# Rotary attention in a fused block: the rotation's sums go to GpSimd, the norms to ScalarE, and the queues are ordered anew

## The chip, the cores and the metric

The kernel runs on the 8 cores of one Trainium2 chip. Each core works on one sequence of the batch, 512 tokens of 128 numbers, with the same program and all of the weights; the cores don't talk to each other. A core has five engines with a queue each: PE (TensorE, matmuls into PSUM), VectorE (DVE in the trace), ScalarE (ACT), GpSimd (POOL) and SyncE (SP), which issues most of the transfers. The metric is device time in microseconds (us) of the slowest core.

## The reference

Layer norms stand in front of four blocks, each added to the stream `x`. Everything is float32.

```python
x = x + _L0_attn_ref(_layernorm(x), ...)   # two gated long convolutions, as transforms
x = x + _L0_ffn_ref(_layernorm(x), ...)    # two layers: local rotary attention, then gated feed-forward
x = x + _L1_attn_ref(_layernorm(x), ...)   # causal attention, one head
x = x + _L1_ffn_ref(_layernorm(x), ...)    # 8 experts, the best 2 of them by gate
```

The change lies in the attention of the second block, which runs twice (DEPTH = 2), with 8 heads of 64 and windows of 64 tokens:

```python
def l2norm(t):
    return t / jnp.clip(jnp.linalg.norm(t, axis=-1, keepdims=True), 1e-12)
...
q, k, v = jnp.split(h @ wqkv, 3, axis=-1)
q = l2norm(q) * qs
k = l2norm(k) * ksc
q, k = rotary_xpos(q, k)        # q * cos * scale + rotate_half(q) * sin * scale, k the same with 1 / scale
o = local_attention(q, k, v)    # softmax(8 q k^T + mask) v over the window and the one before it
x = x + o @ wo
```

The norm is one number for each token and head, so it commutes with the rotation.

## The kernel before, in words

The 512 tokens are four tiles `t` of 128 (the partitions). Within a tile the keys (`n` = 1) and queries (`n` = 0) are half tiles of 128 x 512 (8 heads of 64). Layer norms and the feed-forward go by pairs of tiles.

The attention of one tile is a set of small stages, each of which has a part on one or more engines:

- `qkv` (PE) projects q, k and v; `sq` (ScalarE, L862) writes the squares of q or k from PSUM to SBUF; `vc` copies v.
- `ssq` (VectorE, L1132 and L1134) sums the squares of each head into `ss` plane 0, then clamps them at 1e-24 into plane 1.
- `rope` (VectorE, four instructions through the helper at L1000): two products of swapped halves with the sine table into `t2`, a product with the cosine table in place in PSUM, and their sum into `t1`. The middle and the last wait for the ones before.
- `rn` (GpSimd, L1385) raises the clamped sums to the power -0.5, into plane 2 of `ss`; `kr` (GpSimd, L1391) multiplies the rotated keys by it. The rotated queries are not multiplied: their norm comes in later.
- `qkt` (PE transposes, ScalarE copies) makes `kT` and `qT`; `sim` (PE) computes the scores of two groups of four heads on top of the mask.
- `mx` (VectorE, L1168 and the helper) takes the negated maximum of each head's scores, `peak`, and multiplies it by the query norm, `nm`. `ex` (ScalarE, L899) computes the exponential of each head's 128x128 block with `nm` as bias and the query norm as scale, both read from SBUF.
- `pt` transposes the probabilities, `av` multiplies them by v with a column of ones, `nrm` (VectorE) divides, `ot` transposes, `wo` projects and adds to `y`.

Then come `sh` (token shift and its statistics), `fl` (its layer norm), `fT`, `w1` (with a gelu on ScalarE) and `w2`. `split` cuts weights into a high part (ScalarE) and a low part (GpSimd, L1349). `warm` units are four dummy matmuls each that only keep PE busy; there are 34 of them. `rope0` builds layer 0's cosine and sine tables on GpSimd (L1338).

Some names in the trace are those of memory that is used again: `pack_filters` and `t` are the rotated half tiles `t1`, `pack_dft` and `t` the products `t2`, `arena` holds keys and values, `spectra` the probabilities.

The order is written out by hand: `PROGRAM` holds one list of stage names for each of the four engines, and the nth occurrence of a stage on an engine is its nth key in `KEYS_OF`. For PE a digit behind the dot names the PSUM bank. Each stage waits on semaphores for what it reads and for the buffers that it writes, and each engine works through its list in order. ScalarE loads a table set whenever the next function needs another one (`load_set`).

## Time and profile before

| | us |
|---|---|
| timed runs, median of 3 (lowest to highest) | 189.01 (188.89 to 189.67) |
| the profiled execution's own time | 190.32 |
| its span, slowest core (all cores: 185.5 to 187.9) | 187.9 |
| busy: PE / VectorE / ScalarE / GpSimd | 165.0 / 139.0 / 107.5 / 67.5 |

The page describes the slowest core. Its busy times are of the whole span, its first part digits of 40 slices, and the chain of waits is followed back from the last instruction. A line number is that of the call that issued the instruction; all of VectorE's two-operand instructions go through one helper and so have line L1000. A PE that is busy may hold dummy matmuls (L517).

### The profile page before, as it was taken

The page shows a single profiled execution, that of the slowest core. Times are in us where ns is not written, and L with a number is a line of the kernel's source. Part 1 is how long each engine was busy: PE and PEld are TensorE (multiplying, and loading weights), DVE is VectorE, ACT ScalarE, POOL GpSimd, SP SyncE. Part 2 cuts the span into 40 slices and gives each one's busy share as a digit, 9 for nine tenths or more (in the row PEclk, how much of TensorE's full clock was granted, in tenths as well). Part 3 has the DMA queues.
Part 4 walks back from the last instruction along what each step waited for, and adds up shares of the span by engine and source line. Part 5 has one row for each costly group of instructions (what it writes and reads, how often), then busy time and mean ns, then how long its engine had stood idle before and what let it go on. Part 6 is the DMA issues. An engine that isn't in the chain of part 4 may idle for free.

```text
span 187.5 us, 4271 instructions; the slowest of 8 cores (185.5 to 187.9 us)
## 1 busy us (share of the span) xinstructions
PE 165.0 (88%) x1524; PEld 142.0 (76%) x1524; DVE 139.0 (74%) x456; ACT 107.5 (57%) x243; POOL 67.5 (36%) x66
## 2 busy tenths in 40 slices
PE   6799865998889797698999988797999699999995
PEld 6697764877657585696886857676988599799995
DVE  2734657589999988467999999967567955978363
ACT  2132640295499594873587949499337836845450
POOL 0200991149774808801735658332012110010000
PEclk9999997599999999999999999999999999999999
DMA  5999997022200100000010130100000000000100
GB/s 115 254 315 306 320 339 273 0 57 62 55 2 3 28 3 2 0 3 0 16 46 0 34 85 3 30 0 3 0 3 0 0 0 5 0 0 0 33 0 28
DMA packets 3814, 11.38 MB, mean 61 GB/s; under 512 B 465, under 2 KB 1746, under 8 KB 3410
## 3 DMA queue, kind: packets, MB, share of 16 engines
q1 hardware_dynamic: 3376, 10.79, 19.8%
q10 hardware_dynamic: 418, 0.33, 0.6%
q8 instruction: 12, 0.20, 0.4%
q14 instruction: 8, 0.07, 0.1%
HBM read 8.99 MB, written 0.26 MB: 49 GB/s over the span
## 4 chain that ended last, share of the span: by engine, by line
PE 43%; DVE 41%; issue 7%; ACT 3%; POOL 2%; DMA 2%; DVEq 0%; ACTq 0%; POOLq 0%
PE ps L791 8%; DVE ps L1000 7%; DVE t L1000 6%; DVE ss L1132 5%; DVE peak L1168 4%; PE ps L497 3%; PE ps L686 3%; DVE pack_dft L1000 3%; PE ps L494 3%; PE ps L495 3%; PE ps L723 2%; DVE arena L1000 2%; DMA x<-in_x 2%; PE ps L517 2%; DVE pack_filters L1000 2%
## 5 line engine op out<-in xcount | busy, mean ns | idle before, releaser
L1385 POOL TENSOR_TENSOR ss<-ss,neg_half 128x8 f32<-128x8 f32 x16 | 26.1, 1639 | 20.4 <-DVE ss L1134 20.3
L517 PE MATMUL ps<-still 128*128 128x256 f32 x136 | 23.7, 324 | 1.5 <-DVE qT L993 1.5
L899 ACT ACTIVATE spectra<-ps,nm,ss 128x128 f32<-128x128 f32 x64 | 23.4, 476 | 2.2 <-DVE nm L1000 2.2
L517 PEld LDWEIGHTS ps<-still 128*128 128x128 f32 x136 | 20.7, 222 | 2.1 <-DVE qT L993 1.5
L1354 POOL TENSOR_TENSOR rs<-rs,neg_half 128x2 f32<-128x2 f32 x8 | 5.7, 715 | 37.2 <-DVE rs L1000 37.1
L977 ACT ACTIVATE pack_experts<-ps,pack_experts 128x256 f32<-128x256 f32 x32 | 12.7, 475 | 9.8 <-PE ps L497 8.2
L791 PE MATMUL ps<-pack_experts 128*128 128x128 f32 x128 | 16.0, 277 | 0.0
L791 PEld LDWEIGHTS ps<-pack_experts 128*128 128x128 f32 x128 | 15.0, 192 | 0.1
L1132 DVE TENSOR_REDUCE ss<-sq 128x8 f32<-128x512 f32 x16 | 10.9, 680 | 1.8 <-ACT sq L862 1.7
L862 ACT ACTIVATE sq<-ps 128x512 f32<-128x512 f32 x16 | 9.7, 613 | 4.3 <-PE ps L490 4.2
L657 PE MATMUL ps<-pack_permute,spectra 128*128 128x128 f32 x64 | 9.9, 279 | 2.3 <-ACT spectra L899 2.2
L1323 DVE SCALAR_TENSOR_TENSOR x<-ps,lg,x 128x128 f32<-128x128 f32 x32 | 9.7, 345 | 2.3 <-PE ps L791 2.1
L487 PE MATMUL ps<-wqkv_hi,hT_hi 128*128 128x512 f32 x24 | 10.9, 452 | 0.4 <-ACT hT_hi L849 0.4
L1168 DVE TENSOR_REDUCE peak<-ps 128x4 f32<-128x512 f32 x16 | 10.9, 684 | 0.0
L490 PE MATMUL ps<-wqkv_hi,hT_lo 128*128 128x512 f32 x24 | 10.2, 427 | 0.5 <-DVE hT_lo L1000 0.4
L812 ACT ACT_TABLE_LOAD x7 | 9.0, 1283 | 2.5 <-issue 2.4
L657 PEld LDWEIGHTS ps<-pack_permute,spectra 128*128 128x128 f32 x64 | 7.1, 141 | 4.2 <-ACT spectra L899 3.9
L909 ACT COPY pT<-ps 128x512 f32<-128x512 f32 x16 | 9.5, 624 | 0.9 <-PE ps L657 0.9
L880 ACT COPY arena<-ps 128x512 f32<-128x512 f32 x8 | 4.8, 600 | 9.0 <-PE ps L625 9.0
L488 PE MATMUL ps<-wqkv_lo,hT_hi 128*128 128x512 f32 x24 | 9.9, 413 | 0.0
L671 PE MATMUL ps<-vskew,pT 128*64 128x65 f32 x128 | 9.1, 224 | 0.8 <-issue 0.7
L671 PEld LDWEIGHTS ps<-vskew,pT 128*64 128x64 f32 x128 | 8.1, 137 | 2.3 <-issue 2.1
(213 smaller groups left out, 466.5 us busy)
## 6 DMA issues: line engine op xcount, KB each, us to landing
pack_experts<-in_experts SPq DMA_DIRECT2D x1, 2120.0 KB, 27.0
vskew<-arena SPq DMA_DIRECT2D x14, 130.0 KB, 2.3
pack_attn<-in_attn SPq DMA_DIRECT2D x1, 1280.0 KB, 15.4
pack_ffn<-in_ffn SPq DMA_DIRECT2D x2, 601.0 KB, 19.2
pack_attn<-in_attn SPq DMA_DIRECT2D x1, 1152.0 KB, 19.9
pack_filters<-in_filters SPq DMA_DIRECT2D x1, 768.0 KB, 8.1
pack_dft<-in_dft SPq DMA_DIRECT2D x1, 704.0 KB, 10.1
pack_rope<-in_rope SPq DMA_DIRECT2D x1, 640.0 KB, 11.5
```

The source lines that it names most:

```text
L487: mm(o, acts[0], weights[0], start=True, stop=False)
L490: return mm(o, acts[1], weights[0], start=False, stop=True)
L517: last = mm(o[:, 0:CP], still[:, 0:P], still[:, 0:CP], start=True, stop=True)
L657: last = tr(o[:, j * P:(j + 1) * P], src[:, par, j, :], ident)
L671: last = mm(o[q, j * (DH + 1):(j + 1) * (DH + 1)], weights[:, par, j, q], values[:, t, 2 * j + par, :], start=True, stop=True)
L791: last = mm(o[:, n * D:(n + 1) * D], eh[ring("exA", key, 4)][:, c, n * P:(n + 1) * P], w["e_w2"][:, e, c, :], start=c == 0, stop=c == EH / ...
L899: last = activation(pr[g][:, par, j, :], o[:, j * FRAME:(j + 1) * FRAME], ACT.Exp, bias=nm[:, g, par, j:j + 1], scale=ss[:, ring("sim", (l ...
L977: activation(eh[ring("exA", key, 4)][:, c, :], bank(stage, key, "h")[:, c * CP:(c + 1) * CP], ACT.Relu, bias=w["e_b1"][:, e, c:c + 1]).the ...
L1000: return v.tensor_tensor(o, i0, i1, op)
L1132: v.reduce_sum(ss[:, g4, 0, of_heads], sq[:, of_heads, :], AX).then_inc(sem["ss"], 1)
L1168: v.tensor_reduce(peak[:, g, par, :], bank("sim", (l, t), par).rearrange("p (j k) -> p j k", k=FRAME), AX, ALU.max, negate=True).then_inc( ...
L1385: g_.tensor_tensor(ss[:, g4, 2, of_heads], ss[:, g4, 1, of_heads], neg_half[:, 0:HEADS], ALU.pow).then_inc(sem["rnorm"], 1)
```

## The change

`rope` on VectorE ends after the cosine product, which now goes to `t1` in SBUF; a new stage `rsum` on GpSimd adds `t2` to it. `kr` runs for queries too, so `nm` and the scale of the exponential fall away, and `peak` is the bias. The norm's inverse root is computed on ScalarE by three activations on 128x8 (Relu with a bias of -1e-24, Ln with a bias of 1e-24, Exp with scale -0.5), the first two of which do what the clamp did; GpSimd's pow and VectorE's clamp are gone. ScalarE's table set is the one with both logarithm and exponential. PSUM banks of q and k are free once the products are done. All four lists of `PROGRAM` are new.

```diff
-    "ssq": QK_TILES, "rope": QK_TILES, "rn": QK_TILES, "kr": TILES, "qkt": QK_TILES, "sim": TILES, "mx": HALVES, "ex": HALVES, "pt": HALVES,
+    "ssq": QK_TILES, "rope": QK_TILES, "rsum": QK_TILES, "rn": QK_TILES, "kr": QK_TILES, "qkt": QK_TILES, "sim": TILES, "mx": HALVES, "ex": HALVES, "pt": HALVES,
...
-        hyT sd spec masks cvB split split split split split spec split split split cvB xT sq sq vc xT sq split split
-        sq vc qkt vc sq qkt split qkt qkt sq ex ex pt pt ex ex sq pt pt vc qkt qkt split split sq ot ot qkt ex ex pt
...
+        hyT sd spec masks cvB split split split split split spec split split split cvB split split split xT sq sq xT
+        vc rn sq rn vc sq sq qkt qkt rn rn vc sq ex ex qkt qkt pt pt sq rn rn ex ex sq qkt qkt pt split pt split rn
...
@@ -278,7 +279,7 @@
     if (stage, key) == ("cvB", (0,)):
         return [("inner", "cvZ_sb", 1), ("outer", "cv_in", 1)]
     if stage == "qkv":
-        return [("o", "v_sb", 1) if key[2] == 2 else ("o", "roped", 1)]
+        return [("o", "v_sb", 1) if key[2] == 2 else ("o", "rot", 2)]
     return BANKS[stage]
 
...
         neg_half = sb("neg_half", [P, HEADS])
+        least = sb("least", [P, 2])
 
...
@@ -615,10 +617,7 @@
                                "hT_lo", n_of("hT_lo", (l, t // TP))).then_inc(sem["qkv_ps"], 1)
                 elif stage == "qkt":
                     l, t, n = key
-                    if n:
-                        pe.wait_ge(sem["kr"], n_of("kr", (l, t)))
-                    else:
-                        pe.wait_ge(sem["roped"], n_of("roped", key))
+                    pe.wait_ge(sem["kr"], n_of("kr", key))
                     o = take(stage, key, "T")
                     src = t1[ring("sim", (l, t), 4)][:, n, :, :].rearrange("p h d -> p (h d)")
...
 
-            load_set("exp_and_others")
+            load_set("natural_log_exp_and_others")
+            act.wait_ge(setup_pool, 1)
...
                                bank("qkv", key, "o"), ACT.Square).then_inc(sem["sq_sb"], 1)
+                elif stage == "rn":
+
+                    l, t, n = key
+                    norms = ss[:, ring("sim", (l, t), 4), 2, n * HEADS:(n + 1) * HEADS]
+                    load_set("natural_log_exp_and_others")
+                    act.wait_ge(sem["ss"], n_of("ss", key))
+                    activation(norms, ss[:, ring("sim", (l, t), 4), 0, n * HEADS:(n + 1) * HEADS], ACT.Relu,
+                               bias=least[:, 0:1]).then_inc(sem["log_sb"], 1)
+                    act.wait_ge(sem["log_sb"], n_of("log_sb", key, 1))
+                    activation(norms, norms, ACT.Ln, bias=least[:, 1:2]).then_inc(sem["log_sb"], 1)
+                    act.wait_ge(sem["log_sb"], n_of("log_sb", key))
+                    activation(norms, norms, ACT.Exp, scale=-0.5).then_inc(sem["rnorm"], 1)
                 elif stage == "vc":
...
                     earlier = before("sim", (l, t), 2)
-                    load_set("exp_and_others")
                     if earlier:
 
                         act.wait_ge(sem["pt_ps"], n_of("pt_ps", (*earlier, par)))
+                    load_set("natural_log_exp_and_others")
                     act.wait_ge(sem["nmax"], n_of("nmax", key))
                     o = bank("sim", (l, t), par)
                     for j in range(HEADS // 2):
-                        h = 2 * j + par
                         last = activation(pr[g][:, par, j, :], o[:, j * FRAME:(j + 1) * FRAME], ACT.Exp,
-                                          bias=nm[:, g, par, j:j + 1], scale=ss[:, ring("sim", (l, t), 4), 2, h:h + 1])
+                                          bias=peak[:, g, par, j:j + 1])
                     last.then_inc(sem["exp"], 1)
                 elif stage == "pt":
...
                     v.reduce_sum(ss[:, g4, 0, of_heads], sq[:, of_heads, :], AX).then_inc(sem["ss"], 1)
-                    dve.wait_ge(sem["ss"], n_of("ss", key, 1))
-                    v.tensor_scalar(ss[:, g4, 1, of_heads], ss[:, g4, 0, of_heads], 1e-24, None, ALU.max).then_inc(sem["ss"], 1)
                 elif stage == "rope":
 
...
                     o = bank("qkv", key, "o").rearrange("p (h d) -> p h d", h=HEADS)
+                    earlier = before("sim", (l, t), 2)
+                    if earlier:
+
+                        dve.wait_ge(sem["roped"], n_of("roped", (*earlier, n)))
                     tt(t2[g][:, n, :, 0:H], o[:, :, H:DH], wide(rope_s[l][:, t, n, 0:H], H), ALU.mult)
                     tt(t2[g][:, n, :, H:DH], o[:, :, 0:H], wide(rope_s[l][:, t, n, H:DH], H), ALU.mult).then_inc(sem["rot"], 1)
-                    dve.wait_ge(sem["rot"], n_of("rot", key, 1))
-                    tt(o, o, wide(rope_c[l][:, t, n, :], DH), ALU.mult).then_inc(sem["rot"], 1)
-                    dve.wait_ge(sem["rot"], n_of("rot", key, 2))
-                    tt(t1[g4][:, n, :, :], o, t2[g][:, n, :, :], ALU.add).then_inc(sem["roped"], 1)
+                    tt(t1[g4][:, n, :, :], o, wide(rope_c[l][:, t, n, :], DH), ALU.mult).then_inc(sem["rot"], 1)
                 elif stage == "mx":
                     l, t, par = key
                     g = ring("sim", (l, t))
-                    of_queries = ss[:, ring("sim", (l, t), 4), 2, par:HEADS:2]
                     earlier = before("mx", key, 4)
                     if earlier:
 
                         dve.wait_ge(sem["exp"], n_of("exp", earlier))
                     dve.wait_ge(sem["sim_ps"], n_of("sim_ps", (l, t), par + 1))
                     v.tensor_reduce(peak[:, g, par, :], bank("sim", (l, t), par).rearrange("p (j k) -> p j k", k=FRAME), AX, ALU.max,
-                                    negate=True).then_inc(sem["max"], 1)
-                    dve.wait_ge(sem["max"], n_of("max", key))
-                    dve.wait_ge(sem["rnorm"], n_of("rnorm", (l, t, 0)))
-                    tt(nm[:, g, par, :], peak[:, g, par, :], of_queries, ALU.mult).then_inc(sem["nmax"], 1)
+                                    negate=True).then_inc(sem["nmax"], 1)
                 elif stage == "nrm":
 
...
@@ -1327,6 +1333,8 @@
         @block.gpsimd
         def _(pool):
             g_ = nc.gpsimd
+            g_.memset(least[:, 0:1], -1e-24)
+            g_.memset(least[:, 1:2], 1e-24)
             g_.memset(neg_half[:, :], -0.5).then_inc(setup_pool, 1)
             pool.wait_ge(setup_pool, 1)
...
@@ -1378,18 +1386,19 @@
                     pool.wait_ge(sem["sh_step"], n_of("sh_step", key))
                     g_.tensor_tensor(rs[:, of_pair(p), 1], rs[:, of_pair(p), 0], neg_half[:, 0:TP],
                                      ALU.pow).then_inc(sem["ff_rs"], 1)
-                elif stage == "rn":
+                elif stage == "rsum":
+
+                    l, t, n = key
+                    g, g4 = ring("sim", (l, t)), ring("sim", (l, t), 4)
+                    pool.wait_ge(sem["rot"], n_of("rot", key))
+                    g_.tensor_tensor(t1[g4][:, n, :, :], t1[g4][:, n, :, :], t2[g][:, n, :, :], ALU.add).then_inc(sem["roped"], 1)
+                elif stage == "kr":
                     l, t, n = key
                     g4, of_heads = ring("sim", (l, t), 4), slice(n * HEADS, (n + 1) * HEADS)
-                    pool.wait_ge(sem["ss"], n_of("ss", key))
-                    g_.tensor_tensor(ss[:, g4, 2, of_heads], ss[:, g4, 1, of_heads], neg_half[:, 0:HEADS],
-                                     ALU.pow).then_inc(sem["rnorm"], 1)
-                elif stage == "kr":
-                    g4 = ring("sim", key, 4)
-                    pool.wait_ge(sem["rnorm"], n_of("rnorm", (*key, 1)))
-                    pool.wait_ge(sem["roped"], n_of("roped", (*key, 1)))
-                    g_.tensor_tensor(t1[g4][:, 1, :, :], t1[g4][:, 1, :, :],
-                                     ss[:, g4, 2, HEADS:].unsqueeze(2).to_broadcast([P, HEADS, DH]), ALU.mult).then_inc(sem["kr"], 1)
+                    pool.wait_ge(sem["rnorm"], n_of("rnorm", key))
+                    pool.wait_ge(sem["roped"], n_of("roped", key))
+                    g_.tensor_tensor(t1[g4][:, n, :, :], t1[g4][:, n, :, :],
+                                     ss[:, g4, 2, of_heads].unsqueeze(2).to_broadcast([P, HEADS, DH]), ALU.mult).then_inc(sem["kr"], 1)
 
 
 # ---- launch: one sequence of the batch to each core ----
```

VectorE's queue at the first tile of layer 0, before (`ss` the sums of squares, `pack_dft` and `pack_filters` the products and the rotated half tile):

```order
L1132 TENSOR_REDUCE ss<-sq 128x8
L1134 TENSOR_SCALAR ss<-ss 128x8
L1132 TENSOR_REDUCE ss<-sq 128x8
L1134 TENSOR_SCALAR ss<-ss 128x8
L1000 TENSOR_TENSOR pack_dft<-ps,rope_s0 128x8x32 x2
L1000 TENSOR_TENSOR ps<-ps,rope_c0 128x512
L1000 TENSOR_TENSOR pack_filters<-ps,pack_dft 128x512
```

and in the changed kernel:

```order
L1011 TENSOR_TENSOR pack_dft<-ps,rope_s0 128x8x32 x2
L1011 TENSOR_TENSOR pack_filters<-ps,rope_c0 128x512
L1011 TENSOR_TENSOR pack_dft<-ps,rope_s0 128x8x32 x2
L1011 TENSOR_TENSOR pack_filters<-ps,rope_c0 128x512
L1143 TENSOR_REDUCE ss<-sq 128x8
L1011 TENSOR_TENSOR hT0_lo<-ps,hT0_hi 64x256
L1011 TENSOR_TENSOR hT0_lo<-ps,hT0_hi 64x255
L1143 TENSOR_REDUCE ss<-sq 128x8 x2
```

The clamps and the last step of each rotation are gone, both rotations stand ahead of the sums of squares, and no step of a rotation is in place in PSUM any more.

ScalarE's queue at the same place, before (`sq` squares, `hT0_hi` the layer's input, `arena` copies of v and of transposed keys, `w11_hi` a split):

```order
L862 ACTIVATE sq<-ps 128x512 x2
L870 COPY arena<-ps 128x8x64
L848 CAST hT0_hi<-ps 64x256
L849 CAST hT0_hi<-ps 64x255
L862 ACTIVATE sq<-ps 128x512
L825 CAST w11_hi<-pack_ffn1 128x512
L825 CAST w11_hi<-pack_ffn1 128x170
L862 ACTIVATE sq<-ps 128x512
L870 COPY arena<-ps 128x8x64
```

and in the changed kernel:

```order
L862 ACTIVATE sq<-ps 128x512 x2
L848 CAST hT0_hi<-ps 64x256
L849 CAST hT0_hi<-ps 64x255
L882 COPY arena<-ps 128x8x64
L870 ACTIVATE ss<-ss,least 128x8
L873 ACTIVATE ss<-ss,least 128x8
L875 ACTIVATE ss<-ss 128x8
L862 ACTIVATE sq<-ps 128x512
L870 ACTIVATE ss<-ss,least 128x8
L873 ACTIVATE ss<-ss,least 128x8
L875 ACTIVATE ss<-ss 128x8
L882 COPY arena<-ps 128x8x64
```

Trios on `ss` (Relu, Ln, Exp) stand between the squares and the copies of v, and the splits of `w11` have left the place.

GpSimd's queue from the first norm of layer 0, before (`ss` with `neg_half` is the pow, `pack_filters` and `t11` with `ss` the keys' product):

```order
L1385 TENSOR_TENSOR ss<-ss,neg_half 128x8
L1391 TENSOR_TENSOR pack_filters<-pack_filters,ss 128x512
L1349 TENSOR_TENSOR wqkv1_lo<-pack_attn1,wqkv1_hi 128x512
L1385 TENSOR_TENSOR ss<-ss,neg_half 128x8 x2
L1391 TENSOR_TENSOR t11<-t11,ss 128x512
```

and in the changed kernel:

```order
L1394 TENSOR_TENSOR pack_filters<-pack_filters,pack_dft 128x512 x2
L1400 TENSOR_TENSOR pack_filters<-pack_filters,ss 128x512 x2
L1394 TENSOR_TENSOR t11<-t11,t21 128x512
L1400 TENSOR_TENSOR t11<-t11,ss 128x512
L1394 TENSOR_TENSOR t11<-t11,t21 128x512
L1400 TENSOR_TENSOR t11<-t11,ss 128x512
```

The pows are gone; for each tile sums of both halves and products of both halves follow each other.

## Rows read from the trace of the kernel before

**Rows 1.** The page: busy time by engine, granted clock by slice, chain by engine.
```profile
PE 165.0 (88%) x1524; PEld 142.0 (76%) x1524; DVE 139.0 (74%) x456; ACT 107.5 (57%) x243; POOL 67.5 (36%) x66
...
PEclk9999997599999999999999999999999999999999
...
PE 43%; DVE 41%; issue 7%; ACT 3%; POOL 2%; DMA 2%; DVEq 0%; ACTq 0%; POOLq 0%
```

**Rows 2.** Chain in order of time, 38 to 70 us: shares by line.
```profile
by line: DVE t L1000 20.7%; DVE ps L1000 17.8%; DVE peak L1168 13.0%; DVE ss L1132 11.6%; DVE pack_dft L1000 9.0%; DVE pack_filters L1000 7.0%; issue 6.5%; DVE nm L1000 3.5%; DVE hT_lo L1000 2.3%; DVE ss L1134 1.9%; ACT sq L862 1.9%; PE ps 
```

**Rows 3.** Busy us by stretch: length, PE, PEld, DVE, ACT, POOL; clock; DMA.
```profile
36.86:78.07 41.21, 35.17 (x391) 27.72 (x391) 37.13 (x93) 30.17 (x70) 27.33 (x23) 0.99 0.11 24
89.00:129.33 40.33, 36.28 (x409) 29.31 (x407) 37.26 (x98) 30.61 (x70) 21.63 (x18) 1.00 0.11 25
```

**Rows 4.** Timeline, VectorE, layer 1: start us, length us, engine, line, instruction.
```profile
106.54 0.76 DVE L1000 TENSOR_TENSOR pack_dft<-ps,pack_rope 128x256 f32<-128x256 f32 x2
107.33 0.70 DVE L1000 TENSOR_TENSOR ps<-ps,pack_rope 128x512 f32<-128x512 f32 x1
108.06 0.69 DVE L1000 TENSOR_TENSOR t<-ps,pack_dft 128x512 f32<-128x512 f32 x1
108.67 0.75 DVE L1000 TENSOR_TENSOR pack_dft<-ps,pack_rope 128x256 f32<-128x256 f32 x2
...
111.59 0.69 DVE L1168 TENSOR_REDUCE peak<-ps 128x4 f32<-128x512 f32 x1
...
112.40 0.69 DVE L1132 TENSOR_REDUCE ss<-sq 128x8 f32<-128x512 f32 x1
...
113.20 0.17 DVE L1179 RECIPROCAL rden<-ps 128x4 f32<-128x4 f32 x1
```

**Rows 5.** `nm`: its group (busy, mean | idle), one of it, the GpSimd product beside.
```profile
L1000 DVE TENSOR_TENSOR nm<-peak,ss 128x4 f32<-128x4 f32 x16 | 4.1, 255 | 1.4 <-POOL ss L1385 0.9
...
56.69 0.57 DVE L1000 TENSOR_TENSOR nm<-peak,ss 128x4 f32<-128x4 f32 x1
...
56.20 1.04 POOL L1391 TENSOR_TENSOR t<-t,ss 128x512 f32<-128x512 f32 x1 [0.28 <-DVE t L1000]
```

**Rows 6.** GpSimd: groups (busy us, mean ns | idle), and splits with min/median/max ns.
```profile
L1385 POOL TENSOR_TENSOR ss<-ss,neg_half 128x8 f32<-128x8 f32 x16 | 26.1, 1639 | 20.4 <-DVE ss L1134 20.3
...
L1391 POOL TENSOR_TENSOR t<-t,ss 128x512 f32<-128x512 f32 x6 | 6.3, 1044 | 1.5 <-DVE t L1000 1.5
...
L1349 POOL TENSOR_TENSOR wqkv_lo<-pack_attn,wqkv_hi x6: 1263/1274/1297, 20.9 to 49.0; 128x512 fp32r<-128x512 f32 x6
```

**Rows 7.** ScalarE: groups by shape, and eight exponentials in the timeline.
```profile
L899 ACT ACTIVATE spectra<-ps,nm,ss 128x128 f32<-128x128 f32 x64 | 23.4, 474 | 2.2 <-DVE nm L1000 2.2
...
L954 ACT ACTIVATE l1m<-l1m 128x2 f32<-128x2 f32 x2 | 0.4, 203 | 0.8 <-DVE l1m L1252 0.8
...
L957 ACT ACTIVATE ps<-ps,l1m 128x128 f32<-128x128 f32 x1 | 0.3, 323 | 0.0
...
75.17 2.90 ACT L899 ACTIVATE spectra<-ps,nm,ss 128x128 f32<-128x128 f32 x8 [0.49 <-DVE nm L1000]
```

**Rows 8.** Timeline: shift statistics, addition behind w2, cast, statistics, addition.
```profile
70.16 0.23 DVE L1192 BATCH_NORM_STATS2 st<-y 128x6 f32<-128x64 f32 x1 [0.75 <-PE ps L698]
...
85.81 0.42 DVE L1000 TENSOR_TENSOR y<-ps,y 128x256 f32<-128x256 f32 x1 [1.12 <-PE ps L723]
...
86.77 0.37 ACT L848 CAST hT_hi<-ps 64x256 fp32r<-64x256 f32 x1 [3.09 <-PE ps L606]
...
125.80 0.23 DVE L1192 BATCH_NORM_STATS2 st<-y 128x6 f32<-128x64 f32 x1 [0.75 <-PE ps L698]
...
136.03 0.42 DVE L1000 TENSOR_TENSOR x<-ps,x 128x256 f32<-128x256 f32 x1 [0.66 <-PE ps L723]
```

**Rows 9.** Cores: span and mean granted clock.
```profile
core 0: 185.6 us, clock 1.000
core 1: 187.9 us, clock 0.982
```

61 lines of the change are left out of this document (31 added, 30 removed).

## The prediction

> **What bounds the kernel now.** I read the page of the profile first. VectorE is busy 139.0 us of 187.5, PE 165.0, ScalarE 107.5, GpSimd 67.5, and the chain of waits gives VectorE 41% of the span [rows 1]. A share of the whole span hides the stages, so next comes that chain in order of time, cut to 38 to 70 us, the attention of layer 0. Nearly everything there is VectorE: rotation (`t`, `ps`, `pack_dft`), the maxima `peak`, the sums of squares `ss` [rows 2]. Third, the busy time of the two stretches in which this work lies, from the first square to the end of the last exponential of each layer: VectorE fills 37.13 of 41.21 us (90%) and 37.26 of 40.33 (92%), ScalarE only 30.17 and 30.61, GpSimd 27.33 and 21.63 [rows 3]. So in the attention of both layers the end is set by VectorE's queue. Outside (feed-forward tails, projections, experts) it is chains through PE, and the change leaves that work as it is.
>
> **What VectorE loses.** There are 16 half tiles (two layers, four tiles, q and k). I count from start to start. Neighbours that don't wait for each other overlap by some 0.08 us (0.69 long at 108.06, the next at 108.67); one that waits for its predecessor starts some 0.03 after its end. A rotation now starts at 106.54, 107.33 and 108.06 and the next at 108.67: 2.13 us. Its last step (0.61) goes to GpSimd, and with the two waits go 0.11 each: 0.83 saved, 1.30 left. A sum of squares with its guard takes 112.40 to 113.20, 0.80; without, 0.69 - 0.08 = 0.61, saved 0.19. A maximum with `nm` takes 111.59 to 112.40, 0.81, then 0.61, saved 0.20 [rows 4]. Together 1.22 us a half tile, 19.5 in all. `nm` also stalls: sixteen took 4.1 us where most take 0.16 (2.6), 1.5 too much, and 0.9 went in waiting for the pow. The one at 56.69 took 0.57 and ended at 57.26; a wide GpSimd product had run to 57.24 [rows 5]. With the stalls about 22 us, 11 a layer, go from VectorE.
> The Trainium skill (SBUF — State Buffer, section Who interferes with whom) says that a VectorE instruction with two SBUF inputs and a GpSimd one that reads SBUF exclude each other for the whole instruction. The stalled `nm` agrees. By that rule what is left on VectorE in attention (PSUM with one SBUF input, or a reduction) is free beside GpSimd's new wide work, which changes nothing in the sum below and speaks against a contention rival.
>
> **What GpSimd gets.** It loses 16 pows of 1.64 us (26.1). It gains 16 sums of 128x512 and 8 more products with a broadcast operand, 1.04 us each. An add of two full SBUF operands is not in the trace. Its bounds are the product, 1.04, and the longest full subtract of the splits, 1.30; I take 1.28, as most of those [rows 6]. 16 x 1.28 + 8 x 1.04 = 28.8, so its load grows by 2.7 to some 70 us. By load it isn't the bound. It is in series, though: q used to go from the rotation straight to its transposes and now goes sum, norm, product, at least 1.28 + 1.04 = 2.3 us more for each tile, hidden only where another tile's work stands in front of PE. The rotation tables are now built after six splits instead of before them, in a stretch where GpSimd waits for the second layer norm anyway; I cost that at nothing, and at 2.6 us (two tables) if the cover were gone. A rotation has one new wait, for GpSimd's sum of the tile two before it (the buffer `t2`); behind it VectorE's maxima would queue, but GpSimd would have to lag a whole tile. ScalarE's new wait at the start, for GpSimd's memsets, is over long before its first copy.
>
> **What ScalarE gets.** Each half tile adds three tiny instructions in series (Relu, Ln, Exp on 128x8). A tiny exponential takes 203 ns [rows 7], but none in the trace waits for its own predecessor on this engine. Bounds for the trio: 0.6 us (three short ones without a gap) and 1.64 (the pow it replaces). I take 0.9, near the short rows with small gaps: 16 x 0.9 = 14.4 us. In return the 64 exponentials lose their scale operand. Eight take 2.90 us, 0.35 each from start to start, 476 ns each alone; the one row of 128x128 without it is 323 ns [rows 7]. Bounds: nothing saved, and 0.15. I take 0.10 each, 6.4 us in all, nearer to the row. The number of table loads stays at seven, but one now stands ahead of layer 1's first norm instead of its first exponential.
> The Trainium skill (ScalarE: Activation LUTs, section What ACT_TABLE_LOAD costs) gives about 93 ns for a pointer operand. By the page the exponentials would give 6.0 us back instead of 6.4; the two rows differ by more than that.
>
> **The sum, stage by stage.** With VectorE 11 us lighter in each layer its rest is 26 in either stretch, and ScalarE is the next engine.
> Layer 0: 30.2 + 8 x 0.9 - 32 x 0.10 = 34.2. Out of this stretch move two copies of `pt`, the feed-forward input and the splits of `w11` and `l1_w`, into it one split of `e_w1`, net some 2.8 (a copy of 128x512 is some 0.5 from start to start): 31.4. PE's 35.2 hold dummy matmuls that give way; without them it has about as much as ScalarE. Three engines in lock-step won't be fuller than the lone one was, so I take the 90% of [rows 3]. The stretch is then 34.9 us and ends at 71.8 instead of 78.1. But the shift statistics now stand behind all maxima in VectorE's queue, so I put them at 71.9 instead of 70.16. Layer 1 shows that chain undisturbed, 10.2 us from the statistics at 125.80 to the addition at 136.03; from that addition to layer 1's first cast are 86.77 - 85.81 = 1.0 more [rows 8]. Layer 1 starts at 83.1 instead of 86.8: 3.7 us won.
> Layer 1: 30.6 + 7.2 - 3.2 = 34.6, at 90% 38.5 instead of 40.3: 1.8 won. What follows has nearly the same queues as before.
> Clock: PE's granted clock dips in the slices before 40 us [rows 1]; the slowest core has a mean of 0.982 and a span of 187.9, core 0 1.000 and 185.6 [rows 9]. In the new PE queue three dummy units instead of two stand behind the second convolution, and one ahead of it, so the dip may not come. Bounds: 0 and 2.3 us (the two spans); I take 0.5.
> Sum: 3.7 + 1.8 + 0.5 = 6.0. The profiled execution is 190.3 us (span 187.9 and 2.4 around it), so 184.3. The median of the timed runs is 189.0, 1.3 below it: **183.0 us**.
>
> **Rivals.** (A) *q's new route takes the place of the wait removed.* For: at the start of a layer nothing covers it, and GpSimd's queue alternates sums and products, so a k and a q wait for each other. Against: with VectorE 11 us lighter the rotations come earlier. Price: 1.8 us more in each layer (2.3 us of route, bare on one tile for the most part). Time 183.0 + 3.6 = 186.6.
> (B) *The engines interlock better than 90%.* The queues were drawn up anew around these loads, and nothing forbids 95%. ScalarE's stretches are then 33.1 and 36.4, 1.8 and 2.1 better, and 0.5 more comes with the clock: 178.6; some of it will be lost, 179.5.
> (C) *Slower: the norm on ScalarE costs as much as the pow did.* The trio's instructions wait for each other, and each wait holds up the copies of PE's results queued behind it. At 1.64 us ScalarE's content is 31.4 + 5.9 = 37.3 and 34.6 + 5.9 = 40.5, at 90% 41.4 and 45.0: 0.2 and 4.7 us longer than now, so 193.4. It decides from about 1.3 us a trio on, where layer 1 loses what layer 0 wins. Against it: the row of 0.2 us for one.
> (D) *It does not pay*, since VectorE was only the last of several near limits: PE is busy 36.3 of 40.3 us in layer 1 [rows 3], if with some dummies. Then 188 to 189.
>
> **Chances.** Forecast 0.50, (A) 0.20, (B) 0.13, (C) 0.10, (D) 0.07. The forecast's own range is 180.5 to 185.5. The range that should hold 8 in 10 reaches into (A) and (B): 179.0 to 188.0. A change under 0.5%, 0.9 us, can't be told from none. Beyond it faster is the forecast, (B) and nearly all of (A), 0.82; same 0.07; slower 0.11.
>
> **What would show it.** VectorE busy near 118 us, ScalarE near 115, GpSimd near 70. VectorE's share of the chain well under 41%, ScalarE's and PE's up. The trio near 0.9 us from first start to last end, an exponential 0.25 from start to start, a sum 1.28. Layer 1's first cast of `hT_hi` at 81 to 85 us instead of 86.77, and from layer 1's last exponential to the end the same 58.6 us as now (187.9 less 129.3). Wrong would be: a trio above 1.3 us, transposes of q or k that wait for GpSimd by more than 4 us in a layer, or a PE clock that falls within attention, where fewer dummies stand.

## The result and the profile after

The changed kernel takes 181.93 us in the median of four runs (181.25 to 183.74), the kernel before 188.99 (188.89 to 189.67): a ratio of 0.96, 95% interval 0.955 to 0.965, 7.1 us less. The forecast was 183.0, 1.1 us too long. In most of the later executions the cores of one die, or of both, ran with a granted clock near 0.85, so the experiments from E4 on compare single cores: the median span of those with a clock of 0.985 or more over all executions of a kernel (their number in brackets), and beside it that of the cores near 0.85.

The profiled execution took 182.03 us, its slowest core (6) 179.3; all eight lie between 178.6 and 179.3. From the page of the changed kernel (busy us; the granted clock in tenths by slice; the chain of waits by engine):

```profile
PE 159.5 (89%) x1524; PEld 138.9 (77%) x1524; DVE 121.4 (68%) x408; ACT 111.4 (62%) x291; POOL 70.0 (39%) x76
...
PEclk9999999999999999999999999999999999999999
...
PE 50%; ACT 14%; DVE 14%; POOL 11%; issue 7%; DMA 2%; DVEq 0%; ACTq 0%; POOLq 0%
```

Against [rows 1] (which are of core 5 of before, span 187.5; the slowest, core 1, has 139.1 us of VectorE) VectorE has lost 17.6 us and its share of the chain has gone from 41% to 14%; ScalarE and GpSimd have taken places in the chain. The dip of the clock is gone.

The busy times of the same two stretches as in [rows 3] (first square to the end of the last exponential; columns as there):

```profile
35.39:67.47 32.08, 28.89 (x327) 22.64 (x325) 23.61 (x53) 29.87 (x89) 24.70 (x23) 1.00 0.13 31
82.78:120.54 37.76, 33.20 (x391) 26.97 (x389) 28.49 (x73) 31.88 (x92) 22.37 (x21) 1.00 0.12 27
```

VectorE filled 90 and 92% of these stretches and now fills 74 and 75%. The fullest of the other queues is ScalarE in layer 0 (29.87 of 32.08, 93%), and PE (88%, some of it dummies) with ScalarE (84%) in layer 1. Layer 0's stretch is 9.1 us shorter, layer 1's 2.6. Not all of the 9.1 is won: work has moved out of the stretch (PE has 327 matmuls in it where it had 391), and to layer 1's first cast only 4.3 us are left, as the table below shows.

ScalarE at the first norms, timeline as in [rows 7] (start, length, instruction, in brackets the idle time before it and what ended it):

```profile
39.33 0.30 ACT L870 ACTIVATE ss<-ss,least 128x8 f32<-128x8 f32 x1 [1.26 <-DVE ss L1143]
39.67 0.30 ACT L873 ACTIVATE ss<-ss,least 128x8 f32<-128x8 f32 x1
40.00 0.21 ACT L875 ACTIVATE ss<-ss 128x8 f32<-128x8 f32 x1
40.12 0.58 ACT L862 ACTIVATE sq<-ps 128x512 f32<-128x512 f32 x1
...
44.05 0.30 ACT L870 ACTIVATE ss<-ss,least 128x8 f32<-128x8 f32 x1
...
44.83 0.28 ACT L870 ACTIVATE ss<-ss,least 128x8 f32<-128x8 f32 x1
...
46.55 2.18 ACT L910 ACTIVATE spectra<-ps,peak 128x128 f32<-128x128 f32 x8
```

A trio takes 0.88 us from its first start to its last end (39.33 to 40.21), and 0.78 from start to start (44.05 to 44.83): each of the two waits on its own predecessor costs 0.03 to 0.04 us. Eight exponentials take 2.18 us where they took 2.90 [rows 7].

VectorE's first rotations (same columns):

```profile
36.09 0.75 DVE L1011 TENSOR_TENSOR pack_dft<-ps,rope_s 128x256 f32<-128x256 f32 x2 [0.66 <-ACT sq L862]
36.77 0.68 DVE L1011 TENSOR_TENSOR pack_filters<-ps,rope_c 128x512 f32<-128x512 f32 x1
37.37 0.74 DVE L1011 TENSOR_TENSOR pack_dft<-ps,rope_s 128x256 f32<-128x256 f32 x2
38.03 0.68 DVE L1011 TENSOR_TENSOR pack_filters<-ps,rope_c 128x512 f32<-128x512 f32 x1
38.62 0.67 DVE L1143 TENSOR_REDUCE ss<-sq 128x8 f32<-128x512 f32 x1
```

A rotation is now 1.28 us from start to start (36.09 to 37.37) instead of 2.13 [rows 4].

GpSimd and VectorE, grouped by line (busy, mean ns | idle time before, and what ended most of it):

```profile
L1400 POOL TENSOR_TENSOR t<-t,ss 128x512 f32<-128x512 f32 x12 | 12.5, 1047 | 3.5 <-ACT ss L875 3.1
L1394 POOL TENSOR_TENSOR t<-t 128x512 f32<-128x512 f32 x8 | 10.3, 1292 | 0.2
...
L1177 DVE TENSOR_REDUCE peak<-ps 128x4 f32<-128x512 f32 x16 | 10.3, 684 | 8.4 <-PE ps L646 8.4
```

A sum is 1.29 us, a product 1.05. VectorE now idles 8.4 us ahead of the maxima, for PE's logits: a queue that set the pace has become one that waits.

**Where the 7 us are, by cores.** The profiled executions differ in one more thing than the change: five of before's eight cores had a dip of the clock to half (1.2 GHz) at 30 to 38 us. Two cores of before that cast layer 0's input at the same moment (32.92 us) show its price. PE busy and granted clock by stretch, core 2 of before:

```profile
30.00:33.00 3.00, 2.03 (x11) 0.53 0.50 189
33.00:36.00 3.00, 3.00 (x12) 0.50 0.00 0
36.00:40.00 4.00, 4.00 (x21) 0.87 0.06 15
```

and core 3 of before:

```profile
30.00:33.00 3.00, 1.62 (x15) 1.00 0.48 189
33.00:36.00 3.00, 2.84 (x16) 1.00 0.00 0
36.00:40.00 4.00, 4.00 (x24) 1.00 0.29 67
```

Core 2 starts layer 1 at 85.81 us, core 3 at 84.58: 1.2 us for the dip. None of the changed kernel's eight cores has it. From the two traces, start of the first cast of `hT_hi` in each layer, end of layer 1's last exponential, and span:

| core | layer 0 cast | layer 1 cast | last exponential | span |
|---|---|---|---|---|
| before, 1 (slowest) | 33.87 | 86.77 | 129.33 | 187.9 |
| before, 0 (no dip) | 32.80 | 84.45 | 127.02 | 185.6 |
| after, 6 (slowest) | 33.16 | 80.55 | 120.54 | 179.3 |
| after, 0 | 32.56 | 79.94 | 119.89 | 178.6 |

On core 0 layer 0 gives 4.3 us (51.65 to 47.38), layer 1 with its head 2.6 (42.57 to 39.95), the start 0.2, and the rest is the same (58.6 and 58.7): 7.0 us. The slowest cores differ by 8.6: 1.2 more for the dip, and 0.5 more because core 1 of before had its input late (33.87).

### The profile page after: what moved, and what is told of

It reads as the page before. It is cut to its first block, busy times and chain, and to the rows that moved or that the text cites. A ratio compares the mean times of both kernels' runs of the same rounds, so it can differ in the third digit from the quotient of the medians.

```text
span 179.3 us, 4279 instructions; the slowest of 8 cores (178.6 to 179.3 us)
## 1 busy us (share of the span) xinstructions
PE 159.5 (89%) x1524; PEld 138.9 (77%) x1524; DVE 121.4 (68%) x408; ACT 111.4 (62%) x291; POOL 70.0 (39%) x76
## 4 chain that ended last, share of the span: by engine, by line
PE 50%; ACT 14%; DVE 14%; POOL 11%; issue 7%; DMA 2%; DVEq 0%; ACTq 0%; POOLq 0%
PE ps L790 8%; POOL t L1400 5%; PE ps L685 4%; PE ps L496 4%; POOL t L1394 4%; PE ps L499 4%; PE ps L497 3%; PE ps L722 3%; ACT spectra L910 2%; PE ps L519 2%; PE ps L567 2%; DMA x<-in_x 2%; PE ps L656 2%; PE ps L624 2%; ACT sq L862 2%
## 5 line engine op out<-in xcount | busy, mean ns | idle before, releaser
L519 PE MATMUL ps<-still 128*128 128x256 f32 x136 | 21.8, 306 | 1.5 <-DVE qT L1004 1.5
L519 PEld LDWEIGHTS ps<-still 128*128 128x128 f32 x136 | 18.8, 204 | 1.7 <-DVE qT L1004 1.5
L910 ACT ACTIVATE spectra<-ps,peak 128x128 f32<-128x128 f32 x64 | 17.6, 407 | 2.1 <-DVE peak L1177 2.1
L1177 DVE TENSOR_REDUCE peak<-ps 128x4 f32<-128x512 f32 x16 | 10.3, 684 | 8.4 <-PE ps L646 8.4
L1400 POOL TENSOR_TENSOR t<-t,ss 128x512 f32<-128x512 f32 x12 | 12.5, 1047 | 3.5 <-ACT ss L875 3.1
L1357 POOL TENSOR_TENSOR wqkv_lo<-pack_attn,wqkv_hi 128x512 fp32r<-128x512 f32 x6 | 7.6, 1285 | 12.9 <-ACT wqkv_hi L825 12.9
L624 PE MATMUL ps<-pack_permute,t 128*128 128x128 f32 x48 | 7.7, 282 | 3.3 <-POOL t L1400 3.1
L1394 POOL TENSOR_TENSOR t<-t 128x512 f32<-128x512 f32 x8 | 10.3, 1292 | 0.2
L489 PE MATMUL ps<-wqkv_hi,hT_hi 128*128 128x512 f32 x24 | 10.3, 428 | 0.0
L496 PE MATMUL ps<-zT_hi,e_w_hi 128*128 128x256 f32 x32 | 9.8, 305 | 0.0
```

The costliest lines, as they stand in the source:

```text
L489: mm(o, acts[0], weights[0], start=True, stop=False)
L496: mm(o, weights[0], acts[0], start=True, stop=False)
L519: last = mm(o[:, 0:CP], still[:, 0:P], still[:, 0:CP], start=True, stop=True)
L624: last = tr(o[:, j * P:(j + 1) * P], src[:, j * P:(j + 1) * P], ident)
L910: last = activation(pr[g][:, par, j, :], o[:, j * FRAME:(j + 1) * FRAME], ACT.Exp, bias=peak[:, g, par, j:j + 1])
L1394: g_.tensor_tensor(t1[g4][:, n, :, :], t1[g4][:, n, :, :], t2[g][:, n, :, :], ALU.add).then_inc(sem["roped"], 1)
```

## The experiments

By single cores before is 186.2 us (77) on the chip of E1 to E4 and 185.7 (72) on that of E5 to E8, its cores near 0.85 are at 195.1, and the changed kernel is 178.9 (32) in its first timing.

### Operations or order?

E1, the new operations with PE's and VectorE's old lists (ScalarE's and GpSimd's hold the new stages at the old places; shown against the changed kernel, one line of each list of PE and GpSimd):

```diff
-        spec.2 cvA.3 warm.4 cvB.71 warm.0 warm.2 warm.4 hyO.3 warm.7 warm.0 warm.2 xT.4 warm.1 warm.5 qkv.6 qkv.7 xT.0
+        cvA.2 cvB.34 warm.7 warm.0 hyO.1 warm.2 warm.3 warm.7 xT.0 warm.4 warm.5 qkv.6 qkv.2 qkv.3 xT.7 qkv.1
...
-        lnA lnA split split split split split split rope0 split lnA lnA rsum rsum kr kr rsum kr rsum kr rsum rsum
+        lnA lnA rope0 split split split split split split lnA lnA rsum kr split rsum kr rsum kr split rsum kr
```

> The changed operations (sum and both products on GpSimd, norm trio on ScalarE, no guard, no nm) in the old order of PE and VectorE; on GpSimd each old pow became a sum and, for q, a product, on ScalarE a trio stands just ahead of the copy of its transposes. Theory (the gain needs both: a lighter VectorE and an order that uses it): 184 to 188, VectorE busy near 121, VectorE waiting where the old order has it wait for q's longer way. Rival (the operations alone make the gain): 181 to 183. Rival (the order alone makes it): 189 or slower.

Measured: 225.37 us, ratio to before (191.09 on this chip) 1.18 (1.170 to 1.191). Groups of E1 (as above):

```profile
L625 PE MATMUL ps<-pack_permute,t 128*128 128x128 f32 x48 | 9.4, 328 | 21.9 <-POOL t L1401 21.9
L1178 DVE TENSOR_REDUCE peak<-ps 128x4 f32<-128x512 f32 x16 | 10.6, 686 | 29.6 <-PE ps L647 29.6
L1401 POOL TENSOR_TENSOR t<-t,ss 128x512 f32<-128x512 f32 x12 | 12.5, 1042 | 18.0 <-ACT ss L876 17.5
```

Read from below: GpSimd waits 17.5 us for norms of ScalarE, PE's transposes 21.9 us for GpSimd's products, VectorE 29.6 us for PE's logits. The operations are as short as in the changed kernel (1042 and 686 ns), so it is the order: the route of q and k (square, sum of squares, trio, product) runs bare. That is far above all three expectations. How much of it is due to my places for the trios in ScalarE's old list (each just ahead of the copy of its transposes) no run shows; other places could cost less. E1 also has a mean clock of 0.91 to 0.93, which is part of its time.

E2, the old operations in the new order:

```diff
-        lnA lnA lnB lnB bf sd cvB cvC cvI cvB cvC xadd lnA xadd lnB lnA xT lnB ssq ssq rope xT rope ssq rope rope
+        lnA lnA lnB lnB bf sd cvB cvC cvI cvB cvC xadd lnA xadd lnB lnA xT lnB rope rope ssq xT ssq ssq rope
...
-        lnA lnA rope0 split split split split split split lnA lnA rn kr split rn rn kr split rn rn split kr split rn
+        lnA lnA split split split split split split rope0 split lnA lnA rn kr rn rn kr rn split rn kr rn split
```

> The old operations in the new order of all four queues. Theory: VectorE keeps its 139 us, and 19.5 us more work in attention meets an order made without it, so no faster than before: 188 to 192. Rival (the order alone makes the gain): 182 to 184. What an order can give by itself is the dummies' place ahead of layer 0: the clock stays at full and 1 to 1.5 us come from there, so the start of the first square would be near 35.4 instead of 36.9.

Measured: 202.35 us, ratio 1.056 (1.039 to 1.072); VectorE is busy 139.2 us and has 26% of the chain. ScalarE's exponentials (line, busy, idle before them in E2):

```profile
L901 ACT ACTIVATE spectra<-ps,nm,ss 128x128 f32<-128x128 f32 x64 | 23.4, 487 | 14.4 <-DVE nm L1002 14.4
```

Rotations stand ahead of sums of squares there, and with the long rotation ScalarE waits 14.4 us for `nm` (2.2 in before). The mean clock is 0.96 to 0.98, which is part of the 10 us over the 188 to 192 expected. As tried here, neither half of the change gains anything alone; each costs, and together they give 7 us.

### The norm on ScalarE or as a pow

E3, the norm as a pow in GpSimd's queue, no trio and no clamp (the guard against tiny sums is left out):

```diff
-                elif stage == "rn":
-                    load_set("natural_log_exp_and_others")
-                    act.wait_ge(sem["ss"], n_of("ss", key))
...
+                elif stage == "rn":
+                    pool.wait_ge(sem["ss"], n_of("ss", key))
+                    g_.tensor_tensor(ss[:, g4, 2, of_heads], ss[:, g4, 0, of_heads], neg_half[:, 0:HEADS],
+                                     ALU.pow).then_inc(sem["rnorm"], 1)
```

> The changed kernel with the norm back on GpSimd as one pow of 1.64 us ahead of each product, the trio on ScalarE and the clamp left out. ScalarE loses 13 us, GpSimd gains 26, to 96. Theory: GpSimd is in the chain already in the middle of layer 0 (45 to 60 us) and bounds each tile with 4.65 + 3.3 = 7.9 us, so the time is 4 to 8 us over the changed kernel's 181.9: 186 to 190. Rival (ScalarE is what bounds attention now): faster than 181.9 by up to 3.

Measured: 199.08 us, ratio 1.044 (1.030 to 1.058). From its page and groups:

```profile
PE 43%; POOL 29%; DVE 11%; issue 5%; ACT 5%; DMA 4%; ACTq 0%; DVEq 0%; POOLq 0%
...
L1382 POOL TENSOR_TENSOR ss<-ss,neg_half 128x8 f32<-128x8 f32 x16 | 26.4, 1649 | 0.0
...
L1166 DVE TENSOR_REDUCE peak<-ps 128x4 f32<-128x512 f32 x16 | 10.3, 686 | 24.2 <-PE ps L647 24.2
```

That is more than the 186 to 190 us expected, in part by the clock (mean 0.965 to 0.974). GpSimd is busy 95.6 us, has 29% of the chain, and never idles ahead of a pow. With the rotation's sums on it, it can't keep the norms: 26.4 us there against 16 x 0.78 = 12.5 on ScalarE. The two moves belong together.

### The rotation's sum back on VectorE

E4:

```diff
-                    tt(t1[g4][:, n, :, :], o, wide(rope_c[l][:, t, n, :], DH), ALU.mult).then_inc(sem["rot"], 1)
+                    dve.wait_ge(sem["rot"], n_of("rot", key, 1))
+                    tt(o, o, wide(rope_c[l][:, t, n, :], DH), ALU.mult).then_inc(sem["rot"], 1)
+                    dve.wait_ge(sem["rot"], n_of("rot", key, 2))
+                    tt(t1[g4][:, n, :, :], o, t2[g][:, n, :, :], ALU.add).then_inc(sem["roped"], 1)
```

> The changed kernel with the rotation's sum back on VectorE (three dependent steps again), all else as changed. VectorE gains 16 x 0.83 = 13 us, GpSimd loses 20. Theory: VectorE is now idle for some 10 us in each attention, so part of it is absorbed and q's and k's way is 0.7 us shorter: 182 to 185. Rival (VectorE's load is what counts, each us of it on the path): 189 or more. Rival (GpSimd bounds): under 181.

Measured: 191.23 us, ratio to before 1.004 (0.9996 to 1.008), by single cores 188.1 (68), 9.2 above the changed kernel. Core 0, stretches as above:

```profile
35.86:72.79 36.93, 30.47 (x327) 23.93 (x325) 29.79 (x61) 30.18 (x89) 14.70 (x15) 0.95 0.12 27
88.09:129.38 41.29, 33.81 (x391) 26.86 (x389) 34.36 (x81) 32.20 (x92) 12.38 (x13) 1.00 0.11 25
```

The rival, that VectorE's time counts nearly in full, won over my 182 to 185 us. VectorE is only 81 and 83% full, less than in before, yet 12.3 us more of it (133.7 busy on core 6, against 121.4) cost 9.2, three quarters. The busy share does not tell that. My reading, which no run separates, is that VectorE's steps stand in a chain through four engines (square, sum of squares, trio, product, transposes, logits, maxima), and it can be late without being full. The edit also brings back the two waits inside a rotation and keeps the PSUM bank of q or k until the sum is done, as in before; the 9.2 us contain all three. (The clock of 0.95 in the first stretch is a dip of one slice, which may be part of the 4.9 us that layer 0 is longer; layer 1, at 1.00, is 3.5 longer.) Without this one step the other parts come out 1.9 us behind before (186.2): nothing of the gain is left.

### Seven subtracts, and the addition they hold up

In the changed kernel's trace one VectorE addition ahead of layer 0 takes 1.23 us instead of 0.29. Core 6, VectorE (first two rows) and GpSimd beside it:

```profile
28.79 1.23 DVE L1011 TENSOR_TENSOR x<-x,arena 128x128 f32<-128x128 f32 x1
29.95 0.28 DVE L1011 TENSOR_TENSOR x<-ps,x 128x128 f32<-128x128 f32 x1
...
28.56 1.31 POOL L1357 TENSOR_TENSOR wqkv_lo<-pack_attn,wqkv_hi 128x512 fp32r<-128x512 f32 x1
```

E5 is the changed kernel again, the measure for what follows; its source is unchanged, so it has no diff.

> The changed kernel itself, on the chip of the runs beside it, as their measure. Nothing is changed. Expected: 0.96 of the time of before, as in its first timing (0.955 to 0.965), some 181.5 to 182.5 us on a chip on which before has 189.

Its cores: 179.1 (20), those near 0.85 189.9, so as in the first timing. Its whole times of 191.86 to 192.61 are set by the latter, so the 181.5 to 182.5 expected did not come about.

E6 moves that subtract behind the pows of the second layer norm:

```diff
-        lnA lnA split split split split split split rope0 split lnA lnA rsum rsum kr kr rsum kr rsum kr rsum rsum
+        lnA lnA split split split split split split rope0 lnA lnA split rsum rsum kr kr rsum kr rsum kr rsum
```

> The changed kernel with one GpSimd instruction moved: the second subtract of the splits of layer 1's qkv weights stands behind the two pows of the second layer norm instead of ahead of them. Theory: the VectorE addition at 28.79 us (1.23 us long beside that subtract, 0.3 where nothing of GpSimd's runs beside it) was held up by it, and the chain to layer 0 with it. Then that addition is 0.3 us, the first square is at 34.5 instead of 35.4 us, and the whole is 0.9 us faster (ratio to the changed kernel 0.995). Rival: the subtract only covered a wait for something else, the addition's end or its successors' start stays where it was, and the time is the same to 0.2 us.

Measured: 178.9 (52) and 190.1, no change. Core 6 of E6:

```profile
28.81 0.29 DVE L1011 TENSOR_TENSOR x<-x,arena 128x128 f32<-128x128 f32 x1
29.64 0.29 DVE L1011 TENSOR_TENSOR x<-ps,x 128x128 f32<-128x128 f32 x1 [0.54 <-PE ps L598]
```

The addition is short again, and the next starts at 29.64 instead of 29.95: it waits for PE in any case. A stall of 0.94 us moved what follows by 0.3, and the whole by nothing that these spans show (0.2 us at most); the rival was right.

E7 moves this and six other subtracts to places where GpSimd idles:

```diff
-        split kr kr split split rsum rsum kr kr split split split sh fl sh fl rsum kr rsum kr rsum kr rsum kr rsum
+        kr rsum rsum kr kr split split sh fl split split split split split sh fl rsum kr rsum kr rsum kr rsum kr
```

> The changed kernel with seven subtracts of the weight splits moved to places where GpSimd idles: two of layer 1's qkv weights from the start of attention to the place before the first shift of layer 0, five others (first feed-forward matrix, gate and expert weights) behind the first attention's last sums. Theory: GpSimd's queue, through which the chain of waits runs from 45 to 60 us, sets part of layer 0's attention; with up to 3 subtracts of 1.28 us out of its way the last exponential of layer 0 comes 1 to 2.5 us earlier, and with the second layer norm's stall gone too (0.9 us) the whole is 1.5 to 3 us faster. Rival: ScalarE and PE bound that stretch and GpSimd is only the last of several; then only the 0.9 us of the layer norm come, or the splits collide with VectorE's feed-forward work and the time is the same or 1 us longer.

Measured: 179.1 (24) and 190.0; the one execution with all cores at full clock took 182.69. No change, though the chain of waits names these subtracts (`wqkv_lo`, `w_lo`) at 50 to 56 us. E11 says why.

### Who sets the pace in attention: GpSimd or ScalarE?

E11 leaves out GpSimd's products of q by its norm (so q stays unnormalised); the transposes of q wait for the sum alone:

```diff
-"kr": QK_TILES
+"kr": [(l, t, 1) for l, t in TILES]
...
-                    pe.wait_ge(sem["kr"], n_of("kr", key))
+                    if n:
+                        pe.wait_ge(sem["kr"], n_of("kr", key))
+                    else:
+                        pe.wait_ge(sem["roped"], n_of("roped", key))
```

> The changed kernel without GpSimd's eight products of q by its norm (q stays unnormalised, that is the part left out); the transposes of q wait for the rotation's sum alone, and GpSimd has 8.4 us less. The norms of q are still computed. Theory: q's new route (sum, norm, product) is in the chain of waits, where PE waits 3.3 us for the products, so the time is 2 to 3 us shorter. Rival: the wait passes on to the next late engine (ScalarE's norms and copies), and less than 1 us is won.

Measured: 179.3 (4) and 189.7 against 179.1 and 189.9. GpSimd is 8.2 us lighter (61.8 busy), and nothing is won; the rival was right. The chain of waits, 40 to 60 us, shares by line, on core 2 of E5 (the changed kernel):

```profile
by line: POOL t L1400 25.9%; POOL t L1394 25.3%; issue 13.9%; POOL w_lo L1357 7.5%; POOL wqkv_lo L1357 6.3%; PE ps L624 5.6%; POOL pack_filters L1400 5.3%; DVE ss L1143 3.5%; ACT ss L873 3.1%; ACT qT L898 2.9%; ACT ss L870 2.6%; ACT ss L875
```

and on the same core of E11:

```profile
by line: ACT spectra L913 19.3%; ACT sq L865 12.4%; ACT ss L876 9.3%; ACT pT L923 7.9%; ACT qT L901 7.6%; ACT arena L895 7.1%; ACT ss L873 6.6%; issue 6.5%; ACT arena L885 5.7%; POOL t L1403 5.3%; ACT e_w_hi L828 5.2%; ACT ss L878 4.5%; DVE
```

Almost all GpSimd in the one, almost all ScalarE in the other, and the copy of `pT` behind the last exponentials of layer 0 starts at 67.11 in the one and at 67.04 in the other. So two chains of nearly the same length run side by side there, and the view shows the one that happened to end last. (Both cores fall to a granted clock of 0.81 from 41 us on, alike.)

E8 shortens the other: the Relu goes, the small bias in the Ln is the guard, 16 x 0.33 us less on ScalarE:

```diff
-                    activation(norms, ss[:, ring("sim", (l, t), 4), 0, n * HEADS:(n + 1) * HEADS], ACT.Relu,
-                               bias=least[:, 0:1]).then_inc(sem["log_sb"], 1)
-                    act.wait_ge(sem["log_sb"], n_of("log_sb", key, 1))
-                    activation(norms, norms, ACT.Ln, bias=least[:, 1:2]).then_inc(sem["log_sb"], 1)
+                    activation(norms, ss[:, ring("sim", (l, t), 4), 0, n * HEADS:(n + 1) * HEADS], ACT.Ln,
+                               bias=least[:, 1:2]).then_inc(sem["log_sb"], 1)
```

> The changed kernel with the norm as two ScalarE instructions (Ln with a small bias, Exp) instead of three; the guard of a norm against very small sums (the Relu) is left out. ScalarE loses 16 x 0.33 us = 5.3 us. Theory: ScalarE is the fullest engine of both attention stretches but not alone, so about a third of it counts: 1 to 2.5 us faster. Rival 1: all counts, 5 us faster. Rival 2: the instruction lies in ScalarE's idle time, and nothing changes (under 0.5 us).

and the same kernel once more as E9:

> The norm as two ScalarE instructions (Ln with a small bias in place of the Relu's guard, then Exp), as in the run before, in which the undisturbed cores had spans of 175.4 to 177 us and those of the changed kernel 178.5 to 179.3. Theory: ScalarE's 5.3 us less are worth some 3 us, and the ratio to before is 0.94 to 0.95 (178 to 179.5 us where before has 189). Rival: that difference does not stand in whole timings of all eight cores, and the ratio is 0.96 as for the changed kernel.

Measured: 176.1 (23) and 175.7 (10), 3.0 to 3.4 below the changed kernel; the cores near 0.85 187.8 against 189.9. Whole runs: E9 190.4 in the median against 192.2 for E5, on another chip. Core 0 of E8, stretches:

```profile
34.88:65.47 30.59, 28.49 (x327) 22.61 (x325) 23.40 (x53) 27.50 (x81) 24.74 (x23) 1.00 0.14 32
80.80:116.83 36.03, 32.78 (x391) 27.00 (x389) 28.19 (x73) 29.74 (x84) 22.29 (x21) 1.00 0.12 28
```

ScalarE loses 2.4 and 2.1 us in them, and they are 1.5 and 1.7 us shorter. So some 60% of the 5.3 us of ScalarE's queue counts, more than the third expected, and none of GpSimd's 8.2. The trio stands in both chains, as GpSimd's products wait 3.1 us for it (the L1400 row above), while q's products stand in one; that fits both results. Whether it is ScalarE's load that counts or the length of the way from square to product, both shorter by the Relu, was not separated, and ScalarE is not alone at the limit: time added to VectorE costs three quarters of itself (E4). In the median of cores this version beats both kernels. By whole runs it is less sure: E9's ratio to before, 0.961 (0.955 to 0.967), is the 0.96 of its rival, not the 0.94 to 0.95 expected; but it is of runs with cores near 0.85, and on the same chip E11, as fast as the changed kernel by cores, has 0.971 (0.964 to 0.978). The one execution of E8 with all cores at full clock took 181.2, with cores of 175.5 to 178.9.

### A tiny VectorE instruction put back

E10 puts a product of the size of `nm` behind each half tile's maxima (result unused). Its second operand is q's norm, not k's as the expectation says; the scores behind the maxima needed that one already, so it is there too:

```diff
+                    dve.wait_ge(sem["nmax"], n_of("nmax", key))
+                    dve.wait_ge(sem["rnorm"], n_of("rnorm", (l, t, 0)))
+                    tt(extra[:, g, par, :], peak[:, g, par, :], ss[:, ring("sim", (l, t), 4), 2, par:HEADS:2], ALU.mult)
```

> The changed kernel with a tiny VectorE product put back behind each pair of maxima: 128x4 elements, both operands in SBUF (a maximum and k's norm), result not used, 16 in all; it waits for k's norm, which is there by then. Theory of the price alone: 16 x 0.2 us = 3.2 us of VectorE, of which by the sum's experiment (12.3 us of VectorE cost 8) two thirds would count: 1.5 to 2.5 us. Theory of stalls: in the kernel before such products took up to 0.57 us beside GpSimd, whose wide sums now run there too, so several of the 16 take 0.6 to 1.3 us, VectorE is busy 8 us longer and the time is 3 to 5 us longer. Rival: VectorE now has idle time at this place (it waits 8.4 us for the logits in all), and nothing is lost (under 0.5 us).

Measured: 194.1 against 189.9 on the cores near 0.85 (36 and 20 of them), 4.2 us; the one core at full clock 181.7, 2.6 above. The group (core 6), two of its rows, and GpSimd's rows beside them:

```profile
L1012 DVE TENSOR_TENSOR extra<-peak,ss 128x4 f32<-128x4 f32 x16 | 7.8, 488 | 0.6
...
46.57 0.77 DVE L1012 TENSOR_TENSOR extra<-peak,ss 128x4 f32<-128x4 f32 x1
...
52.98 1.00 DVE L1012 TENSOR_TENSOR extra<-peak,ss 128x4 f32<-128x4 f32 x1
...
46.02 1.30 POOL L1398 TENSOR_TENSOR t<-t 128x512 f32<-128x512 f32 x1
...
52.93 2.04 POOL L1404 TENSOR_TENSOR t<-t,ss 128x512 f32<-128x512 f32 x2
```

Alone such an instruction takes 0.16 us; here their mean is 0.49. The one at 46.57 ends at 47.34, when the sum of 46.02 ends (47.32); that at 52.98 ends at 53.98, when the first of two products ends (52.93 + 1.04). The Trainium skill (SBUF — State Buffer, section Who interferes with whom) says that a VectorE instruction with two SBUF inputs and a GpSimd one that reads SBUF lock each other out for a whole instruction. These two pairs of rows agree. Of VectorE the 16 take 7.8 us of which 2.6 are their own, and they cost 2.6 us on the one core at full clock and 4.2 on the others. The stalls are as the second theory had them (five of the sixteen take 0.60 us or more). Its price of 3 to 5 us holds on the 36 cores, while the 2.6 of the single core is as near to the first theory's 1.5 to 2.5. The rival, that VectorE's idle 8.4 us hide them, is out.

### The clock ahead of layer 0

E12 takes out two dummy units, the one ahead of the second convolution's inverse and one of the three behind it:

```diff
-        warm.0 warm.1 warm.2 warm.3 warm.4 hyT.56 warm.7 warm.0 hyV.12 spec.3 cvA.4 hyG.5 cvB.70 hyG.6 warm.1 spec.2
-        cvA.3 warm.4 cvB.71 warm.0 warm.2 warm.4 hyO.3 warm.7 warm.0 warm.2 xT.4 warm.1 warm.5 qkv.6 qkv.7 xT.0
+        warm.0 warm.1 warm.2 warm.3 warm.4 hyT.56 warm.7 warm.0 hyV.12 spec.3 cvA.4 hyG.5 cvB.70 hyG.6 warm.1
+        spec.2 cvA.3 cvB.71 warm.0 warm.2 hyO.3 warm.7 warm.0 warm.2 xT.4 warm.1 warm.5 qkv.6 qkv.7 xT.0 warm.2
```

> The changed kernel with two of the dummy units of matmuls ahead of layer 0 taken out: the one ahead of the second convolution's inverse and one of the three behind it. Theory: these keep TensorE's granted clock at full through 30 to 40 us, where before had a dip; without them the dip comes back (a digit under 9 in the row PEclk), the first square is 0.5 to 1.5 us later and the whole 0.5 to 2 us slower, with slower single cores as before had them. Rival: the clock stays at full and the real matmuls start earlier, so nothing changes or up to 0.5 us are won.

Measured: 179.1 (7) and 189.9, no change in the median. In the profiled execution two cores are otherwise at full clock: core 7 shows no dip (span 178.9), core 6 does (181.1):

```profile
30.00:33.00 3.00, 2.28 (x13) 0.71 0.31 133
33.00:36.00 3.00, 2.77 (x16) 0.72 0.00 0
36.00:40.00 4.00, 3.84 (x20) 1.00 0.00 0
```

But core 6 was 1.9 us behind core 7 at 13 us already, and 2.1 at the end of layer 1's last exponential: this short dip cost 0.2 us. Two of the cores that are at 0.81 otherwise dip as well; core 4 of E12:

```profile
30.00:33.00 3.00, 2.05 (x11) 0.64 0.32 121
33.00:36.00 3.00, 2.77 (x17) 0.63 0.00 0
```

With all dummy units a dip is rare but not gone; core 1 of E8 has one, and a span of 177.1 where E8's three others at full clock have 175.6 to 176.1:

```profile
33.00:36.00 3.00, 3.00 (x13) 0.54 0.00 0
```

Counted over all profiled executions, the granted clock falls to 0.50 between 27 and 38 us on 10 of 16 cores with PE's old list (before and E1, five each), on 4 of 88 with its new one (the changed kernel and E2 to E11; one core of E2, two of E4, one of E8), and on 3 of 8 in E12. So the new lists keep most of the dips away. That the two dummy units have a part in it rests on the one profiled execution of E12, and the time was not longer without them, against the theory.

## Why the prediction was right, and where it was off

**VectorE bounds both attentions: right.** Taking the sum back alone undoes everything (E4), and 16 tiny instructions take a third or more of the gain back (E10). What the prediction took for granted beside it, that the new lists fit the new loads, carries as much: with the old ones the same operations lose 34 us (E1). VectorE ends at 121.4 us busy; the forecast was 118. The 22 us to go were counted from start to start, with waits and gaps that busy time does not hold: in before the sums are 11.1 us, `nm` 4.1 and the clamps 2.7, and 17.6 went. The largest step was as sized: rotation 1.28, forecast 1.30.

**GpSimd: right.** Sum 1.29 (1.28), product 1.05 (1.04), 70.0 busy (70). The tables behind the splits were costed at nothing, and that held (E6), though the row of 1.23 us looks as if it did not.

**ScalarE: the step that failed by size.** The trio costs 0.78 us in the queue, not 0.9, and an exponential's saving is (2.90 - 2.18) / 8 = 0.09 us, not 0.10: net 12.5 - 5.8 = 6.7 us where I had 8.0. The engine ends at 111.4 busy, not 115; part of the rest is that tiny instructions and their neighbours overlap (the square starts at 40.12 while the Exp of 40.00 runs to 40.21), which counts once. The Trainium skill (ScalarE: Activation LUTs, section What ACT_TABLE_LOAD costs) gives about 93 ns for a pointer operand. With the 0.09 us measured the trace agrees.

**Layer 0, forecast 3.7, measured 4.3 (4.75 on the slowest cores, from first square to layer 1's cast, with part of the dip in it).** Two errors of opposite sign. The stretch holds 29.87 us of ScalarE and not 31.4, and is 93% full, not 90: 32.1 us instead of 34.9. But from the shift statistics to the addition (67.58 to 79.60) it is 12.0 us, where I took layer 1's 10.2 from before [rows 8]; in the changed kernel layer 1 itself takes 11.7 there (115.92 to 127.63). I had carried that chain over unchanged, although the orders behind the attention are new as well.

**Layer 1, forecast 1.8, measured 2.6.** ScalarE's content is 31.88 and not 34.6, and its share 84% and not 90: both were set too high, and in the quotient they nearly cancel (37.8 us against 38.5), which is luck. Of the 2.7 us of content 0.7 is the two sizes above; two other instructions left the stretch (70 with 24 of the trios would be 94, it is 92), and the rest stays open. The flat 90% was the weakest assumption: the four queues reach 93% in one layer and 84% in the other.

**The clock, forecast 0.5.** It is 1.2 us on a core that dips, none on one that does not; the slowest core of the profile of before was one that did, and I had already come 1.3 us down from it to the median. That the forecast came so close to the result is in part luck: between the slowest cores of the two profiles the gain is 8.6 us where the sum has 6.0. Layer 1's first cast is at 80.55 us, ahead of the 81 to 85 that were to show it. But before's profiled execution lay 1.3 us above its median and the changed kernel's lies 0.1, so that 1.1 us are left in the medians. The tail is as forecast (58.6 then, 58.8 now).

**The rivals.** (A), q's new route bare: the chain shows GpSimd from 45 to 60 us, yet without q's products nothing is won (E11), so it is covered. (B), better lock-step: half of it came, in layer 0. (C), a trio as dear as a pow: it takes 0.88 us, well below the 1.3 from which that decides. (D), several near limits: ScalarE is the next one, but 7 us were there to win ahead of it.

## What to carry to other kernels

Cut a bounding engine's queue and re-order all queues in the same step: here the operations alone (with the trios placed as in E1) cost 34 us, the order alone 11, and both together gain 7. The chain of waits names one of the chains that end nearly together: before an engine in it is relieved, leave its work out once and see whether the end moves, as here for GpSimd (no gain) and ScalarE (3 us). And price a tiny instruction with two SBUF operands by what GpSimd runs beside it.

## What was not expected of the hardware

- An activation on 128x8 that waits for its own predecessor starts 0.03 to 0.04 us after its end: three in series cost 0.78 us, half of one GpSimd pow on the same operands (1.64).
- A lockout need not be a delay of the kernel: VectorE's 0.94 us stall at 28.79 lay for the most part in a wait for PE (E6), while sixteen tiny instructions with 5.2 us of stalls cost 2.6 to 4.2 (E10).
- Whether PE's clock falls to half ahead of layer 0 differs from core to core of one execution, and how often goes with the lists: 10 of 16 cores with PE's old one, 4 of 88 with the new, 3 of 8 with two dummy units less. Such a dip cost 1.2 us on core 2 of before, and 0.2 on core 6 of E12.
